# A graph-attention and expert kernel on one core: five edits around the edge loop, from the cut schedule to the select's operand order

## The chip, the cores and the metric

The kernel runs on one core of a Trainium2 chip. The core has five engines, each with its own instruction stream, which meet only through semaphores: TensorE (PE) for matrix products, VectorE (DVE), ScalarE (ACT), GpSimd (POOL), which here issues the indirect DMAs, and SyncE (SP), which issues most other DMAs. The metric is the device time of one execution in microseconds. Before the change it is 2209.78 us, the median of three runs (2209.67 to 2213.99).

## The reference

The input is x, 6250 nodes of 256 values, with 100000 directed edges sorted by target. First comes a graph attention layer, then a mixture of experts, each added to its input:

```
h = (layernorm(x) @ W.T).reshape(n, 8, 32)
alpha = sum(h[src]*a_src) + sum(h[dst]*a_dst) + sum(relu(edge_attr @ edge_W.T + edge_b) * h[dst])
alpha = where(alpha >= 0, alpha, 0.2*alpha)
ex = exp(alpha - segment_max(alpha, dst)[dst])
out = segment_sum(h[src] * ex/segment_sum(ex, dst)[dst], dst) + bias ;  x = x + out
x = x + sum over the top 2 of 8 experts of weight * (gelu(norm(x) @ W1 + b1) @ W2 + b2)
```

## The kernel before

Five functions run one after the other: `prepare`, `edges`, `attend`, `route`, `experts`. The change touches the first two.

**prepare.** Nodes are 49 tiles of 128, in seven groups of seven. For each tile DVE normalises, PE transposes (L356), ACT copies the transpose out of PSUM (L291), PE multiplies by W (L363), ACT copies the product to SBUF (L295). The products go to a table in HBM, `h_tab`, one DMA per group, and the last of them releases POOL's gathers of the next stage. Beside this, twelve indirect DMAs (L208) bring edge lists in "slots", one slot being a pair of 128-edge tiles, and the edge attributes are split into three bf16 pieces: ACT makes the first (L310, `first_part`) and the second (L314, `second_part`), DVE the remainders (L486, `without_first`) and the third (L491, `third_part`). This is done for four groups g of 128 slots. `FIRST[g]` is the tile at which `first_part(g)` stands in ACT's stream, and the other parts stand at fixed distances behind it. `first_part` waits for all twelve indirect DMAs. `first_cut` and `second_cut` are the counts that DVE waits for.

**edges.** 440 slots in 55 chunks of eight, one step t of a loop written out per slot. On each engine the order inside a step is the order of the code. In a step DVE makes `product` (L904, for the logits of the newest slot), `message` (L912, rows of a slot that lies 17 steps back, times their weights) and `take_sums` (L924). Once in each chunk it also makes the running maxima of the chunk (`logits`, `tile_ends`, `chain_tiles`, `shift`, `fall_factors`, `node_scale`), and twice `select` (two instructions at L895), which turns 1024 target numbers into a 0/1 matrix in place. PE makes `expand` (L811), `aggregate` (L832, the scatter by target), `reduce` (L822) and `encode` (L797), and once in each chunk some small products, among them `factors` (L856) and `to_rows` (L862). `to_rows` writes the PSUM bank that the messages of the chunk before read, so it waits for the last of those messages. ACT makes the relu (L710), the one-hot matrices (L717, L719), copies (L704), and in steps 3 to 10 clears the accumulator (`clear_sums`, L729). POOL issues two indirect DMAs per slot (L645) that gather the source rows into a ring of 20 slots.

Of the kernel before, what the change touches and what calls it, by code (L numbers as in the profile page):

```python
# [118 lines left out]
def prepare(nc, c, d):  # L119

    with ExitStack() as ctx:
# [51 lines left out]
        values = [ea_rows[:, g, :].rearrange("p (k f e) -> p f k e", k=U, f=EF + 1)[:, 0:EF] for g in range(SG)]  # L173
        FIRST = [22 + 5 * g for g in range(SG)]
        first_cut, second_cut = (1, 3, 5, 7), (2, 4, 6, 8)
        assert 2 * EF * UE + PW <= 2 * GT * IN
# [89 lines left out]
        def _(act):  # L266
# [51 lines left out]
            for i in range(GROUPS):  # L318
                for k in range(GT):
                    for g in range(SG):  # L320
                        if i * GT + k == FIRST[g]:
                            first_part(g)
                        if i * GT + k == FIRST[g] + 5:
                            second_part(g)
# [66 lines left out]
        def _(dve):  # L391
# [139 lines left out]
            for i in range(1, GROUPS):  # L531
                deviations(i)
                for k in range(GT):
                    for g in range(SG):
                        if i * GT + k == FIRST[g] + 13:
                            third_part(g)
                        if i * GT + k == FIRST[g] + 8:
                            without_first(g)
                    normalise(i, k)
                    if i + 1 < GROUPS:  # L540
                        statistics(i + 1, k)
# [22 lines left out]
def edges(nc, c, d):  # L564
# [6 lines left out]
    with ExitStack() as ctx:  # L571
# [127 lines left out]
        def _(act):  # L699
# [20 lines left out]

            def clear_sums(k):

                if k == 0:
                    act.wait_ge(c.lists_stored, 16 * SG)
                    act.wait_ge(c.links_stored, 32)
                    act.wait_ge(c.rel_stored, 16)
                    act.wait_ge(ends_listed, 2)
                n = ACC_WORDS // CS
                nc.scalar.activation(acc[:, k * n:(k + 1) * n], c.ones[:, 0:1].to_broadcast([P, n]), ACT.Copy, scale=0.0).then_inc(cleared, 1)  # L729

            def first_edge(ch):
# [30 lines left out]
            for t in range(STEPS):  # L762
# [19 lines left out]
                for ch in due(t, 8):  # L782
                    exponent(ch)
                if 3 <= t < 3 + CS:
                    clear_sums(t - 3)

        @block.tensor
        def _(pe):
# [64 lines left out]
            def factors(ch):  # L853
                pe.wait_ge(joined, 2 * ch + 1)
                pe.wait_ge(diag_made, ch + 1)
                nc.tensor.matmul(ps[:, SM, 0:H], c.ones[0:H, :], diag, start=True, stop=True).then_inc(factored, 1)  # L856
# [32 lines left out]
        def _(dve):  # L889
            def select(half):  # L890

                dve.wait_ge(rel_loaded[half % OT], (half // OT + 1) * 16)
                for u in range(0, 4, 2):
                    part = oht[:, half % OT, u * UE:(u + 2) * UE].rearrange("p (a b) -> p b a", a=2)
                    last = nc.vector.tensor_scalar(part, part, c.iota_p[:, :], None, ALU.is_equal)  # L895
                last.then_inc(oht_made, 1)
# [9 lines left out]
            def message(a):  # L906

                if a % CS == 0:
                    dve.wait_ge(ex_made, a // CS + 1)
                part = rows[:, a % RING, :, 0:HD].rearrange("p k (h f) -> p k h f", h=H)  # L910
                weights = ps[:, EX, a % CS * U * H:(a % CS + 1) * U * H].rearrange("p (k h) -> p k h", h=H)
                nc.vector.tensor_tensor(part, part, weights.unsqueeze(3).to_broadcast([P, U, H, D]), ALU.mult).then_inc(msg_made, 1)  # L912

# [92 lines left out]
            for t in range(STEPS):  # L1006
# [15 lines left out]
                for ch in due(t, 6):  # L1022
                    chain_tiles(ch)
                for ch in due(t, 7):
                    fall_factors(ch)
                    shift(ch)
                for ch in due(t, 8):
                    node_scale(ch)
                if t % CS == 0 and CS <= t < SLOTS:
                    select(t // CS * 2 + 1)  # L1030
# [753 lines left out]
```

## Time and profile before

| what | us |
|---|---|
| median of three runs | 2209.78 |
| the profiled execution, its own time | 2209.78 |
| its span | 2208.0 |
| stretch of `prepare` | 0 to 82 |
| stretch of `edges` | 82 to about 1250 |
| busy PE / DVE / ACT / POOL over the span | 2079.3 / 1574.6 / 1278.6 / 1306.8 |

The times of one stretch are read from the trace of one execution. The page's first and second parts say which engine is busy where: up to about 1250 us both PE and DVE stand at nine tenths or more in nearly every slice, behind it PE alone. "Idle before" in a row is the time that the engine stood still ahead of that instruction, with the engine or DMA that ended the wait. Neighbouring DVE instructions overlap a little, so what one of them costs is the distance from its start to the start of the next, which is less than its own duration.

### The profile page before, as it was taken

The numbers are of one execution on the slowest core, as the hardware profiler recorded it, in microseconds if no ns is written. First come the engines' busy times: TensorE is split into PE (matmuls) and PEld (weight loads), VectorE is DVE, ScalarE is ACT, GpSimd is POOL, SyncE is SP. The second block draws the span as 40 slices with busy tenths as digits, with TensorE's granted clock in tenths as the row PEclk, the third lists the DMA queues.
The fourth block names the chain that finished last, engine by engine and source line by source line (L and its number), as shares of the span: only waits on it lengthen the run. The fifth ranks groups of instructions, "written<-read, shape, count | busy, mean of one in ns | idle before, by whom it ended". The sixth has DMA issues, their size and how long they took to land. (4 is left out here: it accounts for less than half of the span.)

```text
span 2208.0 us, 40886 instructions
## 1 busy us (share of the span) xinstructions
PE 2079.3 (94%) x11567; PEld 1603.9 (73%) x11568; DVE 1574.6 (71%) x3782; ACT 1278.6 (58%) x3507; POOL 1306.8 (59%) x1434
## 2 busy tenths in 40 slices
PE   7799999999999999999999686899999999999997
PEld 5566666666666666666666486898888888888886
DVE  8589999999999999999999997444433434334442
ACT  4688778778777787787787565333222332233222
POOL 2377777777777777777777100355555555555554
PEclk9999999999999999999999856999999999999999
DMA  8755555555556556556555787222222222222221
GB/s 255 229 168 176 168 165 177 169 166 176 167 167 176 165 169 177 160 172 177 155 174 158 272 275 133 48 33 33 36 35 34 33 33 34 38 33 33 33 36 27
DMA packets 164044, 279.60 MB, mean 127 GB/s; under 512 B 36736, under 2 KB 115361, under 8 KB 163778
## 3 DMA queue, kind: packets, MB, share of 16 engines
q0 software_dynamic: 66720, 149.75, 28.4%
q1 hardware_dynamic: 88618, 121.01, 17.3%
q10 hardware_dynamic: 8568, 7.25, 1.0%
q8 instruction: 56, 0.92, 0.2%
q14 instruction: 82, 0.67, 0.1%
HBM read 240.94 MB, written 36.97 MB: 126 GB/s over the span
## 5 line engine op out<-in xcount | busy, mean ns | idle before, releaser
L645 POOL DMA_INDIRECT arena<-h_tab,src x880 | 872.3, 991 | 311.8 <-issue 242.5
L1610 ACT ACTIVATE arena<-psum,arena 128x128 f32<-128x128 f32 x840 | 239.4, 368 | 558.4 <-PE psum L1550 558.4
L832 PE MATMUL psum<-arena 128*128 128x264 f32 x1760 | 485.3, 399 | 0.8 <-DVE arena L924 0.4
L811 PE MATMUL psum<-arena 128*128 128x256 f32 x1760 | 477.8, 395 | 1.1 <-ACT arena L704 0.6
L1550 PEld LDWEIGHTS psum<-arena 128*128 128x128 f32 x3360 | 385.2, 192 | 45.0 <-DVE arena L1633 25.9
L1550 PE MATMUL psum<-arena 128*128 128x128 f32 x3360 | 403.4, 278 | 8.6 <-DVE arena L1633 6.5
L1584 PE MATMUL psum<-arena 128*128 x1680 | 384.4, 382 | 0.8 <-issue 0.2
L811 PEld LDWEIGHTS psum<-arena 128*128 128x128 f32 x1760 | 317.7, 190 | 91.4 <-issue 52.8
L832 PEld LDWEIGHTS psum<-arena 128*128 128x128 f32 x1760 | 311.5, 189 | 94.9 <-issue 44.9
L904 DVE SCALAR_TENSOR_TENSOR arena<-arena,a_dst,psum 128x512 f32<-128x512 f32 x440 | 323.3, 735 | 39.8 <-PE psum L811 32.1
L1584 PEld LDWEIGHTS psum<-arena 128*128 128x128 f32 x1680 | 310.9, 190 | 46.8 <-issue 6.2
L717 ACT ACTIVATE arena<-iota_row,nrel 128x128 f32<-128x128 f32 x880 | 304.6, 395 | 0.0
L912 DVE TENSOR_TENSOR arena<-arena,psum 128x512 f32<-128x512 f32 x440 | 299.0, 680 | 0.6 <-ACT arena L756 0.6
L1663 DVE TENSOR_TENSOR arena<-psum,arena 128x256 f32<-128x256 f32 x105 | 44.7, 425 | 318.6 <-DMA arena<-gates,idx 315.8
L1500 POOL TENSOR_TENSOR gate<-ones 1x1 f32<-1x1 f32 x210 | 94.1, 448 | 280.6 <-DVE arena L1665 278.1
L719 ACT ACTIVATE arena<-arena,ones 128x256 f32<-128x256 f32 x440 | 223.7, 508 | 14.3
L710 ACT ACTIVATE arena<-psum 128x1024 f32<-128x1024 f32 x220 | 222.1, 1009 | 7.1 <-PE psum L797 7.1
L1521 POOL DMA_INDIRECT out_rows<-arena,idx x105 | 181.6, 1730 | 53.2 <-issue 27.0
L924 DVE TENSOR_TENSOR arena<-arena,psum 128x264 f32 x440 | 186.4, 424 | 28.9 <-PE psum L832 20.8
L704 ACT COPY arena<-arena 128x256 f32 x440 | 174.3, 397 | 3.9 <-issue 2.3
L895 DVE TENSOR_SCALAR arena<-arena,iota_p 128x512 f32<-128x512 f32 x220 | 148.1, 756 | 6.7 <-DMA arena<-rel_list 6.7
L1627 DVE COPY arena<-arena 128x1024 f32 x210 | 139.6, 706 | 0.0
(225 smaller groups left out, 1940.0 us busy)
## 6 DMA issues: line engine op xcount, KB each, us to landing
arena<-rel_list SPq DMA_DIRECT2D x110, 512.0 KB
arena<-in_W SPq DMA_DIRECT2D x16, 1024.0 KB, 12.9
arena<-h_tab,src POOLq DMA_INDIRECT x880
arena<-ea_slots SPq DMA_DIRECT2D x440, 27.0 KB
arena<-in_x SPq DMA_DIRECT2D x12, 896.0 KB, 8.7
h_tab<-arena SPq DMA_DIRECT2D x6, 924.0 KB, 6.3
out_rows<-arena SPq DMA_DIRECT2D x5, 896.0 KB, 5.3
xn<-arena ACTq DMA_DIRECT2D x5, 896.0 KB, 6.8
```

Of the source, the lines that this page charges most:

```text
L645: pool.indirect_dma_start(rows[:, s % RING, k, :], None, d.h_tab[:, :], bass.IndirectOffsetOnAxis(ap=c.src[:, s * U + k:s * U + k + 1], ax ...
L710: nc.scalar.activation(renc[:, g % RENC, :, :], ps[:, ENC:ENC + 2, :], ACT.Relu).then_inc(relu_done, 1)
L717: nc.scalar.activation(oh[:, a % OH, k, :], c.iota_row[:, :], ACT.Square, bias=c.nrel[:, a * U + k:a * U + k + 1]).then_inc(square_made, 1)
L719: nc.scalar.activation(oh[:, a % OH, :, :], oh[:, a % OH, :, :], ACT.Relu, bias=c.ones[:, 0:1], scale=-1.0).then_inc(oh_made, 1)
L811: last = nc.tensor.matmul(ps[:, HDT + x, y * UE:(y + 1) * UE], hj[:, (s // 2 * 2 + y) % HJ, x * P:(x + 1) * P], oht[:, half % OT, (u + y) ...
L832: last = nc.tensor.matmul(ps[:, AGG + a % 2, 0:HS], oh[:, a % OH, k, :], rows[:, a % RING, k, :], start=(k == 0), stop=(k == U - 1))
L904: nc.vector.scalar_tensor_tensor(part, part, c.a_dst[:, x:x + 1], ps[:, HDT + x, :], ALU.add, ALU.mult).then_inc(prod_made, 1)
L912: nc.vector.tensor_tensor(part, part, weights.unsqueeze(3).to_broadcast([P, U, H, D]), ALU.mult).then_inc(msg_made, 1)
L924: nc.vector.tensor_tensor(a_j, a_j, ps[:, AGG + a % 2, 0:HS], ALU.add).then_inc(acc_made, 1)
L1550: last = nc.tensor.matmul(ps[:, UP + 2 * b + h // 4, h % 4 * P:(h % 4 + 1) * P], w_now[:, b, m, h * P:(h + 1) * P], xT[:, b, m * P:(m + 1) ...
L1584: last = nc.tensor.matmul(ps[:, DOWN + b, 0:IN], hT[:, b, h * P:(h + 1) * P], w2[:, ds(e_now * (HC * IN) + h * IN, IN)], start=(h == 0), s ...
L1610: last = nc.scalar.activation(hT[:, b, h * P:(h + 1) * P], ps[:, UP + 2 * b + n, h % 4 * P:(h % 4 + 1) * P], ACT.Gelu, bias=b1_now[:, b, h ...
```

## The change

Five edits:

- The cut schedule of `prepare`: `first_part` at tiles 16, 22, 28, 34 in place of 22, 27, 32, 37, the other parts at distances 7, 9 and 15 in place of 5, 8 and 13.
- `clear_sums` goes from ACT (steps 3 to 10) to DVE (steps 8 to 15), as a memset.
- `select` reads and writes its operand in order of address, where it alternated between its two halves.
- `message` is two instructions of 256 columns in place of one of 512.
- `shift` stands ahead of `fall_factors` on DVE, and PE's `factors` waits for the end of `shift`, where it waited for its first instruction.

```
-        FIRST = [22 + 5 * g for g in range(SG)]
-        first_cut, second_cut = (1, 3, 5, 7), (2, 4, 6, 8)
+        FIRST = [16 + 6 * g for g in range(SG)]
+        first_cut, second_cut = (1, 2, 4, 6), (3, 5, 7, 8)
...
-                        if i * GT + k == FIRST[g] + 5:
+                        if i * GT + k == FIRST[g] + 7:
                             second_part(g)
...
-                        if i * GT + k == FIRST[g] + 13:
+                        if i * GT + k == FIRST[g] + 15:
                             third_part(g)
-                        if i * GT + k == FIRST[g] + 8:
+                        if i * GT + k == FIRST[g] + 9:
                             without_first(g)
...
             def factors(ch):
-                pe.wait_ge(joined, 2 * ch + 1)
+                pe.wait_ge(shifted, ch + 1)
...
                 for u in range(0, 4, 2):
-                    part = oht[:, half % OT, u * UE:(u + 2) * UE].rearrange("p (a b) -> p b a", a=2)
+                    part = oht[:, half % OT, u * UE:(u + 2) * UE]
                     last = nc.vector.tensor_scalar(part, part, c.iota_p[:, :], None, ALU.is_equal)
...
-                part = rows[:, a % RING, :, 0:HD].rearrange("p k (h f) -> p k h f", h=H)
-                weights = ps[:, EX, a % CS * U * H:(a % CS + 1) * U * H].rearrange("p (k h) -> p k h", h=H)
-                nc.vector.tensor_tensor(part, part, weights.unsqueeze(3).to_broadcast([P, U, H, D]), ALU.mult).then_inc(msg_made, 1)
+                part = rows[:, a % RING, :, :]
+                for k in range(U):
+                    by_head = part[:, k, 0:HD].rearrange("p (h f) -> p h f", h=H)
+                    last = nc.vector.tensor_tensor(by_head, by_head, ps[:, EX, (a % CS * U + k) * H:(a % CS * U + k + 1) * H].unsqueeze(2).to_broadcast([P, H, D]), ALU.mult)
+                last.then_inc(msg_made, 1)
...
-                nc.scalar.activation(acc[:, k * n:(k + 1) * n], c.ones[:, 0:1].to_broadcast([P, n]), ACT.Copy, scale=0.0).then_inc(cleared, 1)
+                nc.vector.memset(acc[:, k * n:(k + 1) * n], 0.0).then_inc(cleared, 1)
...
-                if 3 <= t < 3 + CS:
-                    clear_sums(t - 3)
...
                 for ch in due(t, 7):
+                    shift(ch)
                     fall_factors(ch)
-                    shift(ch)
                 for ch in due(t, 8):
                     node_scale(ch)
+                if CS <= t < 2 * CS:
+                    clear_sums(t - CS)
```

ACT's stream in `prepare`, before, around the first cut (L310). L291 and L295 are the two copies of one tile, L286 the square root of a group:

```order
L291 COPY arena<-psum 128x256 [waits p_h,p_xT]
L295 COPY arena<-psum 128x264 [waits p_h]
L286 ACTIVATE arena<-arena,eps 128x7 [waits p_var]
L310 CAST arena<-arena 128x768 [waits p_xn,p_tilegat]
L291 COPY arena<-psum 128x256 [waits p_h,p_xT]
L295 COPY arena<-psum 128x264 [waits p_h]
```

The same engine after the change. This L286 is that of the group before, so the first cut stands here six tiles earlier:

```order
L286 ACTIVATE arena<-arena,eps 128x7 [waits p_var]
L291 COPY arena<-psum 128x256 [waits p_h,p_xT]
L295 COPY arena<-psum 128x264 [waits p_h]
L310 CAST arena<-arena 128x768 [waits p_xn,p_tilegat]
L291 COPY arena<-psum 128x256 [waits p_h,p_xT]
L295 COPY arena<-psum 128x264 [waits p_h]
```

L310, which waits for the indirect DMAs (`p_tilegat`), now stands ahead of the copies of tiles 17 to 22, which stood ahead of it.

DVE's stream at the start of `edges`, before, steps 9 to 13. L904 is `product`, L933 and L937 are `logits`:

```order
L904 SCALAR_TENSOR_TENSOR arena<-arena,a_dst,psum 128x512 [waits g_hd,g_relu] x3
L933 TENSOR_TENSOR arena<-psum,arena 128x128 [waits g_gat1,g_gat0,g_back]
L937 SCALAR_TENSOR_TENSOR arena<-arena 128x128 [waits g_alpha]
L904 SCALAR_TENSOR_TENSOR arena<-arena,a_dst,psum 128x512 [waits g_hd,g_relu]
L895 TENSOR_SCALAR arena<-arena,iota_p 128x256x2 [waits g_rel1]
L895 TENSOR_SCALAR arena<-arena,iota_p 128x256x2
L904 SCALAR_TENSOR_TENSOR arena<-arena,a_dst,psum 128x512 [waits g_hd,g_relu]
```

The same steps after the change, with the lines that the functions now have (L892 `product`, L912 `clear_sums`, L883 `select`):

```order
L892 SCALAR_TENSOR_TENSOR arena<-arena,a_dst,psum 128x512 [waits g_hd,g_relu]
L912 MEMSET arena 128x1617
L892 SCALAR_TENSOR_TENSOR arena<-arena,a_dst,psum 128x512 [waits g_hd,g_relu]
L912 MEMSET arena 128x1617
L892 SCALAR_TENSOR_TENSOR arena<-arena,a_dst,psum 128x512 [waits g_hd,g_relu]
L933 TENSOR_TENSOR arena<-psum,arena 128x128 [waits g_gat1,g_gat0,g_back]
L937 SCALAR_TENSOR_TENSOR arena<-arena 128x128 [waits g_alpha]
L912 MEMSET arena 128x1617
L892 SCALAR_TENSOR_TENSOR arena<-arena,a_dst,psum 128x512 [waits g_hd,g_relu]
L912 MEMSET arena 128x1617
L883 TENSOR_SCALAR arena<-arena,iota_p 128x512 [waits g_rel1]
L883 TENSOR_SCALAR arena<-arena,iota_p 128x512
```

A memset now stands behind the product of every step from 8 to 15.

DVE's stream in steps 7 and 8 of a chunk, before (L981 is `fall_factors`, L970 to L976 are `shift`):

```order
L912 TENSOR_TENSOR arena<-arena,psum 128x2x256
L924 ISA [waits g_acc,g_agg]
L924 TENSOR_TENSOR arena<-arena,psum 128x264
L981 SCALAR_TENSOR_TENSOR arena<-ident,arena 8x8 [waits g_factor]
L970 TENSOR_TENSOR arena<-psum,tile_mask 128x32 [waits g_spread]
L973 TENSOR_REDUCE arena<-arena 128x2 [waits g_joined]
L942 SCALAR_TENSOR_TENSOR arena<-arena 128x128 [waits g_joined]
L944 SCALAR_TENSOR_TENSOR arena<-arena 128x128 [waits g_scanned]
L976 TENSOR_TENSOR arena<-arena 128x128 [waits g_scanned]
L904 SCALAR_TENSOR_TENSOR arena<-arena,a_dst,psum 128x512 [waits g_hd,g_relu]
```

And after, where `message` is L901:

```order
L901 TENSOR_TENSOR arena<-arena,psum 128x256 x2
L924 ISA [waits g_acc,g_agg]
L924 TENSOR_TENSOR arena<-arena,psum 128x264
L970 TENSOR_TENSOR arena<-psum,tile_mask 128x32 [waits g_spread]
L973 TENSOR_REDUCE arena<-arena 128x2 [waits g_joined]
L942 SCALAR_TENSOR_TENSOR arena<-arena 128x128 [waits g_joined]
L944 SCALAR_TENSOR_TENSOR arena<-arena 128x128 [waits g_scanned]
L976 TENSOR_TENSOR arena<-arena 128x128 [waits g_scanned]
L981 SCALAR_TENSOR_TENSOR arena<-ident,arena 8x8 [waits g_factor]
L892 SCALAR_TENSOR_TENSOR arena<-arena,a_dst,psum 128x512 [waits g_hd,g_relu]
```

`fall_factors` (L981), on which PE's `factors` waits, has moved behind the five instructions of `shift`.

## Rows read from the trace of the kernel before

**Rows 1.** Busy time by stretch: stretch, PE, PEld, DVE, ACT, POOL, clock, DMA.

```profile
82.00:1250.00 1168.00, 1129.00 (x5500) 753.32 (x5500) 1074.11 (x2491) 920.74 (x2331) 872.65 (x883) 0.99 0.59 172
```

**Rows 2.** DVE in order of time, one chunk of edges: start, duration, instruction, idle.

```profile
605.15 0.75 DVE L904 SCALAR_TENSOR_TENSOR arena<-arena,a_dst,psum 128x512 f32<-128x512 f32 x1 [0.40 <-PE psum L811]
605.82 0.68 DVE L912 TENSOR_TENSOR arena<-arena,psum 128x512 f32<-128x512 f32 x1
606.41 0.42 DVE L992 TENSOR_TENSOR arena<-arena 128x256 f32 x1
606.75 0.22 DVE L994 TENSOR_TENSOR arena<-arena 128x8 f32 x1
...
609.57 1.28 DVE L895 TENSOR_SCALAR arena<-arena,iota_p 128x512 f32<-128x512 f32 x2
610.66 0.74 DVE L904 SCALAR_TENSOR_TENSOR arena<-arena,a_dst,psum 128x512 f32<-128x512 f32 x1
...
617.13 0.21 DVE L981 SCALAR_TENSOR_TENSOR arena<-ident,arena 8x8 f32<-8x8 f32 x1
...
618.82 0.74 DVE L904 SCALAR_TENSOR_TENSOR arena<-arena,a_dst,psum 128x512 f32<-128x512 f32 x1
619.48 0.68 DVE L912 TENSOR_TENSOR arena<-arena,psum 128x512 f32<-128x512 f32 x1
620.08 0.42 DVE L924 TENSOR_TENSOR arena<-arena,psum 128x264 f32 x1
```

**Rows 3.** PE in order of time, at the end of that chunk.

```profile
618.48 0.38 PE L856 MATMUL psum<-arena,ones 8*128 8x8 f32 x2
618.80 1.16 PE L832 MATMUL psum<-arena 128*128 128x264 f32 x4
620.31 0.30 PE L862 MATMUL psum<-ident,arena 128*128 128x128 f32 x1 [0.35 <-DVE arena L912]
```

**Rows 4.** The page's part 5, POOL's gathers: busy and mean ns, idle.

```profile
L645 POOL DMA_INDIRECT arena<-h_tab,src x880 | 872.3, 991 | 311.8 <-issue 242.5
```

**Rows 5.** POOL in order of time, in that chunk.

```profile
608.02 0.94 POOL L645 DMA_INDIRECT arena<-h_tab,src  x1 [0.30 <-issue]
609.27 1.71 POOL L645 DMA_INDIRECT arena<-h_tab,src  x1 [0.30 <-issue]
```

**Rows 6.** ACT in order of time, in prepare.

```profile
38.70 0.38 ACT L295 COPY arena<-psum 128x264 f32<-128x264 f32 x1 [0.27 <-PE psum L363]
...
46.05 0.83 ACT L310 CAST arena<-arena 128x768 bf16<-128x768 f32 x1
```

**Rows 7.** DVE in order of time, in prepare.

```profile
46.05 1.22 DVE L470 TENSOR_TENSOR arena<-arena 128x1024 f32<-128x1024 int32 x1 [2.28 <-DMA arena<-in_ea_rows,arena]
```

**Rows 8.** PE in order of time, in prepare.

```profile
39.82 1.06 PE L363 MATMUL psum<-arena 128*128 128x264 f32 x4
...
40.94 1.06 PE L363 MATMUL psum<-arena 128*128 128x264 f32 x4
...
47.21 1.16 PE L363 MATMUL psum<-arena 128*128 128x264 f32 x4 [0.55 <-ACT arena L291]
...
68.18 1.16 PE L363 MATMUL psum<-arena 128*128 128x264 f32 x4 [0.88 <-ACT arena L291]
```

**Rows 9.** Busy time by stretch, as Rows 1, between prepare and edges.

```profile
81.00:84.50 3.50, 0.00 (x0) 0.00 (x0) 0.17 (x3) 0.76 (x3) 0.48 (x1) 1.00 0.69 219
85.00:95.00 10.00, 7.08 (x18) 4.00 (x18) 4.29 (x9) 3.44 (x7) 7.55 (x8) 0.50 0.84 225
```

**Rows 10.** Groups by line, 0 to 150 us, small DVE forms: busy us, mean ns, idle.

```profile
L421 DVE MEMSET arena<- 128x1536 bf16 x1 | 1.3, 1338 | 0.3 <-issue 0.3
...
L424 DVE TENSOR_SCALAR tri<-iota_row,iota_p 128x128 f32<-128x128 f32 x1 | 0.3, 275 | 0.0
...
L434 DVE TENSOR_SCALAR tile_mask<-iota_row,arena 128x16 f32<-128x16 f32 x1 | 0.2, 227 | 0.0
```

**Rows 11.** DVE in order of time, start of edges.

```profile
108.42 0.75 DVE L904 SCALAR_TENSOR_TENSOR arena<-arena,a_dst,psum 128x512 f32<-128x512 f32 x1 [0.32 <-PE psum L811]
111.82 0.75 DVE L904 SCALAR_TENSOR_TENSOR arena<-arena,a_dst,psum 128x512 f32<-128x512 f32 x1 [2.65 <-ACT arena L710]
...
113.49 0.75 DVE L904 SCALAR_TENSOR_TENSOR arena<-arena,a_dst,psum 128x512 f32<-128x512 f32 x1 [0.40 <-PE psum L811]
```

More of the change, by code:

```diff
@@ L719, in one_hot @@
                 nc.scalar.activation(oh[:, a % OH, :, :], oh[:, a % OH, :, :], ACT.Relu, bias=c.ones[:, 0:1], scale=-1.0).then_inc(oh_made, 1)
[L721 to L728, printed above, removed]
-                nc.scalar.activation(acc[:, k * n:(k + 1) * n], c.ones[:, 0:1].to_broadcast([P, n]), ACT.Copy, scale=0.0).then_inc(cleared, 1)
             def first_edge(ch):
@@ L909, in message, with clear_sums @@
                     dve.wait_ge(ex_made, a // CS + 1)
-                part = rows[:, a % RING, :, 0:HD].rearrange("p k (h f) -> p k h f", h=H)
-                weights = ps[:, EX, a % CS * U * H:(a % CS + 1) * U * H].rearrange("p (k h) -> p k h", h=H)
-                nc.vector.tensor_tensor(part, part, weights.unsqueeze(3).to_broadcast([P, U, H, D]), ALU.mult).then_inc(msg_made, 1)
+                part = rows[:, a % RING, :, :]
[3 more added lines that the diff above has]
+                last.then_inc(msg_made, 1)
+            def clear_sums(k):
+                if k == 0:
+                    dve.wait_ge(c.lists_stored, 16 * SG)
+                    dve.wait_ge(c.links_stored, 32)
+                    dve.wait_ge(c.rel_stored, 16)
+                    dve.wait_ge(ends_listed, 2)
+                n = ACC_WORDS // CS
+                nc.vector.memset(acc[:, k * n:(k + 1) * n], 0.0).then_inc(cleared, 1)
             def take_sums(a, js):
```

## The prediction

> **What bounds the kernel now.** I read the page's first two parts, then the busy times by stretch, then one chunk of `edges` in order of time on DVE, PE and POOL. The five edits lie in `prepare` and `edges`. What follows them is untouched and starts when they end, so a shift of that end goes into the time whole. In `edges` PE is busy for 1129 of 1168 us and DVE for 1074 [rows 1]. Neither has room to hide much. The reader is to see in the chunk at 600 us how the two share the bound. DVE waits for PE at 605.15, then never again until 620 [rows 2]. PE waits for DVE once, at `to_rows` (L862, 620.31), released by the `message` that starts at 619.48 [rows 2, 3]. So a chunk of about 20.8 us is a relay: 15.0 us set by DVE (605.15 to 620.16), then 5.8 us set by PE, which is packed with products there.
>
> POOL looks like a third bound. Its 880 calls never stand still longer than the 0.30 us between two of them [rows 4, 5], and 880 x (0.99 + 0.30) = 1135 us is nearly the whole stage. But a call alone takes 0.94 us and most do; the long ones (1.71 us at 609.27) begin as a `select` begins at 609.57 [rows 2, 5]. Sixteen calls at 0.94 + 0.30 are 19.8 us, a microsecond short of the chunk, so POOL is stretched by `select` and would otherwise be ahead.
>
> **1. The cut schedule.** The first `first_part` waits for all twelve indirect DMAs. They land at 46.05: DVE's L470 waits for the same and starts then, and so does the cut [rows 6, 7]. ACT now reaches the cut behind the copy that starts at 38.70, so at 39.0, and stands for 7 us. PE's product of tile 16 starts at 39.82 and that of tile 17, at 40.94 before [rows 8], needs the copy behind the cut, so it starts near 47.2, as the product of tile 23 did. A tile takes 40.94 - 39.82 = 1.11 us [rows 8]. Six of them are lost: 6.7 us. I take back 1 us: the store of the third group no longer competes with the landing, and cuts that stood two on one tile (a PE wait of 0.88 [rows 8]) now stand on neighbours. One thing is added. Between the stages PE stands still and the granted clock is 0.50, the 1.2 GHz level, from 85 to 95 us, after 1.00 to 84.5 [rows 9]. The new wait is 6.2 us long against 7.3 there. If it too is followed by the low level for some 7 us, another 3.4 us go. I take 1.3. Term: 6.7 - 1.0 + 1.3 = **+7 us**, bounds +3 and +10. What would hide it is ACT's slack, and that ends at tile 17.
>
> **2. The memsets.** One of 1536 columns takes 1338 ns [rows 10], so 1617 take 1.41, or 1.35 from start to start. Eight are 10.8 us on DVE. The first is hidden in the wait for the next target list. The other seven, 9.4 us, meet DVE idle times of 0.32, 2.65 and 0.40 us in these steps [rows 11], 3.4 in all, and three shorter selects give 1.0. PE, and with it the first exponent and the first message, wait behind them. Term: **+5 us**. ACT loses eight instructions of 1.5 us, which end one of these waits earlier, but the attribute and target DMAs hold the steps up to 8 back anyhow. Bounds: 0 if all is hidden, +8 if no idle time is used.
>
> **3. The message.** One of 512 columns costs 620.08 - 619.48 = 0.60 us from start to start. One of 256 costs 606.75 - 606.41 = 0.34 [rows 2], or 0.33 if I allow for rounding. Two cost 0.07 more. DVE's stretch of the relay holds six messages: **+0.40 us** a chunk. Bounds: 0, and 0.96 where the two don't overlap (2 x 0.42 - 0.68 = 0.16 each). By the Trainium skill (VectorE: DVE Perf Modes, The TRN2 errata) an instruction with a PSUM source costs 120 cycles beside its columns, 0.125 us for the second half. By that the term were 0.75. The rows of 0.34 and 0.60 speak for the smaller price.
>
> **4. The select.** Two instructions cost 610.66 - 609.57 = 1.09 us [rows 2], 0.545 each. In order of address the nearest forms are 227 ns for 16 columns and 275 for 128 [rows 10], 0.43 ns a column, so some 440 to 475 for 512, and 0.085 less from start to start: 0.36 to 0.39. I take 0.365. One pair stands in DVE's stretch (609.57), the other near 620.5, where PE sets the pace. So **-0.36 us** a chunk. Bounds: 0, and -0.41 (0.34 each, as 256 columns of L992).
>
> **5. Order of shift and factors.** `fall_factors` starts at 617.13 now and would start behind `shift`, near 618.7 [rows 2]. PE's L856 then starts at about 619.04 in place of 618.48, and L832 and L862 behind it 0.56 later. L862 has 0.35 us of waiting to spend [rows 3] and L832 some slack ahead of it, so little is left: **+0.08 us**, bounds 0 and 0.2. ACT's exponent comes 0.14 us earlier, which nobody waits for.
>
> **6. The lock between select and gather.** The call at 609.27 is stretched by 0.77 us [rows 5]. Shorter selects stretch POOL less, which gains nothing while POOL is ahead. But POOL's phase against DVE moves, and a select that has to wait for a call is now as likely to fall into DVE's stretch. Value **+0.12 us**, bounds 0 and 0.25. The Trainium skill (SBUF — State Buffer, SBUF: two separate sides) says that VectorE in a mode with two ports and GpSimd hold the shared pair for a whole instruction and exclude each other. The long call agrees. By that a select in order of address must still meet it.
>
> Terms 3 to 6: 0.40 - 0.36 + 0.08 + 0.12 = +0.24 us a chunk, times 53 full chunks = **+13 us**. Sum against the execution profiled, 2209.78 us, which is also the median: 2209.8 + 7 + 5 + 13 = **2235 us**, 1.1% slower.
>
> **The rivals.**
>
> A, POOL is the bound. For it: POOL never waits for the ring. Then only its stretching counts. Its mean call is 0.991 against 0.94, 0.05 x 880 = 44 us, and shorter selects remove about half, 22 us. The memsets are hidden behind the gathers, and `prepare` still costs 7. Time: 2210 - 22 + 7 = 2195, faster. It decides if DVE's waits on PE grow as POOL's calls shrink. Against it: the undisturbed calls of a chunk are 1 us too short.
>
> B, the lock falls into the stretch that sets the chunk. Each pair of selects there waits, and the order costs its bound: 0.40 - 0.36 + 0.2 + 0.25 = 0.49, x 53 = 26. Time 2248.
>
> C, the select doesn't get faster: no term 4. 0.40 + 0.08 + 0.12 = 0.60, x 53 = 32. Time 2254. For it: no row shows a 512-column form with a pointer operand in order of address.
>
> D, the loop doesn't move: 3, 4, 5 and 6 cancel. Only the terms ahead of it stay: 2222.
>
> **How the numbers follow.** Forecast 0.57, D 0.17, B 0.12, A 0.07, C 0.07. The forecast's own range is 2225 to 2246. Toward D and B the range grows to 2215 to 2253, which leaves out A, C and the ends. What a measurement here can tell from no change is 0.2%, 4.4 us. Faster by more has 0.07 (A). Within it 0.05: parts of A and D in which `prepare` and the memsets are mostly hidden. Slower 0.88.
>
> **What would show it.** Right: ACT idle for 7 us ahead of the first cut, released by the indirect DMA; PE's first product behind it near 47.2, with a granted clock below 1.00 after it or not (that decides 1.3 against 3.4); the gathers starting near 91 where they started at 84; the first message 4 to 6 us later than that shift alone; the chunk at 21.0 to 21.1 us; `message` at 0.42 twice; `select` at 0.45 to 0.48 a piece; POOL waiting for `aggregate` to free the ring now and then, and its mean call below 0.99. Wrong: a chunk under 20.8 us (A), a first cut that doesn't wait, or selects still at 0.73 (C). The least certain are term 6, which rests on a phase that I can't compute, and the length of the low clock in term 1.

## The result, and the profile after

The changed kernel takes 2244.9 us (median of four runs, 2243.2 to 2248.2). The kernel before, on the same chip, takes 2210.05. The ratio is 1.0155, with a 95% interval of 1.0138 to 1.0173: slower by 34 us. The prediction said 2235, with a range of 2215 to 2253. So the sign and the range held, and the time lies 10 us above the forecast.

The profiled execution of the changed kernel took 2239.24 us (span 2237.4), which is 5.7 us below its median. The traces are compared by milestones, in us from the start of the span:

| milestone | before | after | difference | added since the last |
|---|---|---|---|---|
| last copy of a product in `prepare` ends | 81.05 | 89.86 | +8.8 | +8.8 |
| first gather of `edges` | 84.02 | 93.17 | +9.1 | +0.3 |
| first `take_sums` starts | 129.5 | 145.8 | +16.3 | +7.1 |
| last `take_sums` ends | 1249.4 | 1273.4 | +24.0 | +7.7 |
| first gelu of `experts` | 1395.8 | 1419.7 | +23.8 | -0.2 |
| end | 2208.0 | 2237.4 | +29.5 | +5.6 |

The four rows with a cost of their own are `prepare`, the start of `edges` (here called start-up), the loop, and, unforeseen, the experts.

**Prepare.** ACT in order of time around the first cut (start, duration, instruction, idle before). L295 and L310 answer to [rows 6]:

```profile
38.72 0.38 ACT L295 COPY arena<-psum 128x264 f32<-128x264 f32 x1 [0.27 <-PE psum L363]
46.23 0.83 ACT L310 CAST arena<-arena 128x768 bf16<-128x768 f32 x1 [7.14 <-DMA arena<-in_ea_rows,arena]
```

And PE's products in `prepare`, which answer to [rows 8]:

```profile
38.73 1.06 PE L363 MATMUL psum<-arena 128*128 128x264 f32 x4
47.39 2.12 PE L363 MATMUL psum<-arena 128*128 128x264 f32 x4 [7.38 <-ACT arena L291]
49.74 1.96 PE L363 MATMUL psum<-arena 128*128 128x264 f32 x4
51.92 1.52 PE L363 MATMUL psum<-arena 128*128 128x264 f32 x4
53.49 1.06 PE L363 MATMUL psum<-arena 128*128 128x264 f32 x4
```

The cut waits 7.14 us for the indirect DMAs, as forecast. PE stands for 7.38 us, and then the same product takes 2.12, 1.96 and 1.52 us before it is back at 1.06: the low clock did follow the wait. The granted clock is 0.50, the 1.2 GHz level, from 44 to 52 us. Its last part, as a stretch (us, PE, PEld, DVE, ACT, POOL, clock, DMA):

```profile
50.00:52.00 2.00, 2.00 (x7) 1.46 (x7) 0.73 (x2) 0.61 (x2) 0.00 (x0) 0.50 0.00 0
```

**The loop.** DVE in one chunk, which answers to [rows 2] (L892 `product`, L901 `message`, L883 `select`, L981 `fall_factors`):

```profile
604.53 0.75 DVE L892 SCALAR_TENSOR_TENSOR arena<-arena,a_dst,psum 128x512 f32<-128x512 f32 x1 [0.40 <-PE psum L799]
605.20 0.74 DVE L901 TENSOR_TENSOR arena<-arena,psum 128x256 f32<-128x256 f32 x2
605.86 0.42 DVE L992 TENSOR_TENSOR arena<-arena 128x256 f32 x1
...
609.02 1.00 DVE L883 TENSOR_SCALAR arena<-arena,iota_p 128x512 f32<-128x512 f32 x2
609.95 0.73 DVE L892 SCALAR_TENSOR_TENSOR arena<-arena,a_dst,psum 128x512 f32<-128x512 f32 x1
...
618.16 0.21 DVE L981 SCALAR_TENSOR_TENSOR arena<-ident,arena 8x8 f32<-8x8 f32 x1
...
618.95 0.73 DVE L901 TENSOR_TENSOR arena<-arena,psum 128x256 f32<-128x256 f32 x2
619.62 0.41 DVE L924 TENSOR_TENSOR arena<-arena,psum 128x264 f32 x1
```

PE at the end of that chunk, which answers to [rows 3] (L844 `factors`, L850 `to_rows`):

```profile
618.51 0.35 PE L844 MATMUL psum<-arena,ones 8*128 8x8 f32 x2 [0.58 <-DVE arena L981]
618.80 1.16 PE L820 MATMUL psum<-arena 128*128 128x264 f32 x4
619.83 0.30 PE L850 MATMUL psum<-ident,arena 128*128 128x128 f32 x1
```

Two messages cost 605.86 - 605.20 = 0.66 us where one cost 0.60. The pair of selects costs 609.95 - 609.02 = 0.93 where it cost 1.09. DVE's stretch, from the product that waited for PE to the `take_sums` behind the last message, is 619.62 - 604.53 = 15.09 us; before, 620.08 - 605.15 = 14.93 [rows 2]. PE's wait has moved from `to_rows` to `factors`. The mean chunk, over 40 of them, is 20.92 us against 20.83: +0.09, not +0.24.

The gathers, in the page's part 5 (busy and mean ns, idle), hardly differ from [rows 4]:

```profile
L645 POOL DMA_INDIRECT arena<-h_tab,src x880 | 873.0, 992 | 330.7 <-issue 249.7
```

### The profile page after: what moved, and what is told of

Its sections match the earlier page's. It is cut to its first block and busy times, and to the rows that moved or that the text cites. A ratio compares the mean times of both kernels' runs of the same rounds, so it can differ in the third digit from the quotient of the medians.

```text
span 2237.4 us, 41327 instructions
## 1 busy us (share of the span) xinstructions
PE 2084.7 (93%) x11567; PEld 1610.7 (72%) x11568; DVE 1579.2 (71%) x4230; ACT 1266.8 (57%) x3499; POOL 1313.9 (59%) x1434
## 5 line engine op out<-in xcount | busy, mean ns | idle before, releaser
L892 DVE SCALAR_TENSOR_TENSOR arena<-arena,a_dst,psum 128x512 f32<-128x512 f32 x440 | 322.4, 733 | 31.5 <-PE psum L799 27.9
L901 DVE TENSOR_TENSOR arena<-arena,psum 128x256 f32<-128x256 f32 x880 | 324.6, 407 | 1.8 <-ACT arena L746 1.8
L1502 POOL TENSOR_TENSOR gate<-ones 1x1 f32<-1x1 f32 x210 | 100.6, 479 | 279.7 <-DVE arena L1667 277.2
L1523 POOL DMA_INDIRECT out_rows<-arena,idx x105 | 188.2, 1792 | 53.2 <-issue 26.9
L1499 POOL DMA_INDIRECT arena<-xn,idx x102 | 109.3, 1072 | 24.6 <-issue 24.2
```

The lines of the kernel that those rows point to most:

```text
L892: nc.vector.scalar_tensor_tensor(part, part, c.a_dst[:, x:x + 1], ps[:, HDT + x, :], ALU.add, ALU.mult).then_inc(prod_made, 1)
L901: last = nc.vector.tensor_tensor(by_head, by_head, ps[:, EX, (a % CS * U + k) * H:(a % CS * U + k + 1) * H].unsqueeze(2).to_broadcast([P, ...
L1523: pool.indirect_dma_start(d.out[:, :], bass.IndirectOffsetOnAxis(ap=c.idx[:, b, 1:2], axis=0), y[:, b, :], None, compute_op=ALU.add).then_ ...
```

## The experiments

Each starts from the kernel before unless it says otherwise. "Alone" means that one edit of the change and nothing else. The ratio is always to the kernel before, run beside it on the same chip.

### The cut schedule alone

```
-        FIRST = [22 + 5 * g for g in range(SG)]
-        first_cut, second_cut = (1, 3, 5, 7), (2, 4, 6, 8)
+        FIRST = [16 + 6 * g for g in range(SG)]
+        first_cut, second_cut = (1, 2, 4, 6), (3, 5, 7, 8)
```

(with the distances 7, 9 and 15)

> Only the cut schedule is changed. Theory: the profile of the changed kernel puts 8.8 us on the end of prepare (7.4 us of PE standing for the copy behind the cut, then products at the 1.2 GHz level up to about 52 us), and nothing later gives it back or adds to it: time 2210 + 9 = 2219, first gather 9 us later, chunk of 20.83 us unchanged. Rival: the late start also costs something in the last stage, where the changed kernel was 5.5 us longer than before with the same code: 2224.

Measured: 2217.74 us, ratio 1.0036 (1.0024 to 1.0048), so 8 us. The last copy ends at 88.63, 7.6 us later. The rest of the kernel only follows, and the rival's 2224 is excluded.

### The same, with PE kept busy through the wait

```
+                    if i * GT + k == 16:
+                        for _ in range(13):
+                            nc.tensor.matmul(ps[:, VAL, 0:HS], c.ident[:, :], rhs_h[:, 0, :], start=True, stop=True)
```

Thirteen products into a bank that nobody reads stand behind tile 16's.

> The cut schedule alone, and 13 products of 264 columns into a PSUM bank that nobody reads, behind the product of tile 16, so that PE works through most of its wait. Theory: the low clock that followed the wait was worth 3 us; with PE at work the granted clock stays at 1.00 from 47 to 57 us and prepare ends 3 us earlier than with the cut schedule alone: 2216. Rival (the loss is the six tiles alone): same time as with the cut schedule alone, within 1 us.

Measured: 2216.87 us, ratio 1.0030 (1.0017 to 1.0043). The time doesn't tell the two apart (one microsecond lies within both intervals), the traces do. Stretches around the wait (stretch, us, PE, PEld, DVE, ACT, POOL, clock, DMA), with the cuts alone:

```profile
44.00:47.20 3.20, 0.00 (x0) 0.00 (x0) 0.21 (x1) 1.08 (x3) 0.00 (x0) 0.50 1.07 370
47.30:50.00 2.70, 2.70 (x7) 2.14 (x8) 1.43 (x4) 0.99 (x4) 0.00 (x0) 0.50 0.19 60
50.00:52.00 2.00, 2.00 (x10) 1.60 (x9) 1.28 (x4) 0.90 (x3) 0.00 (x0) 0.89 0.00 0
```

and with the filling:

```profile
44.00:47.20 3.20, 1.81 (x10) 1.30 (x8) 0.16 (x1) 1.02 (x3) 0.00 (x0) 1.00 0.75 277
47.30:50.00 2.70, 2.66 (x14) 2.28 (x15) 2.25 (x6) 1.55 (x6) 0.00 (x0) 1.00 0.01 4
```

From 47.3 to 50 us PE gets through 14 instructions in place of 7. The last copy ends at 87.15 against 88.63, and the first gather starts at 90.12 against 91.86 us. So in this pair of traces 1.7 of the cut schedule's 8 us are the low clock, not the 3 that I expected, and the rest is the stall. In the trace of the whole change, with the same code in `prepare`, the clock is still 0.50 from 50 to 52 us, where it is 0.89 here, and the gathers start at 93.17: there the low clock costs 3.1 us by the same comparison.

### The memsets alone

```
-                if 3 <= t < 3 + CS:
-                    clear_sums(t - 3)
...
+                nc.vector.memset(acc[:, k * n:(k + 1) * n], 0.0).then_inc(cleared, 1)
...
+                if CS <= t < 2 * CS:
+                    clear_sums(t - CS)
```

> Only clear_sums moves from ScalarE to VectorE. Theory: the first take_sums comes 6 to 7 us later and the loop keeps that distance: 2216 to 2217. Rival (POOL is the bound of the edge stage, since its queue never stands still): the delay is hidden behind the gathers, 2210.

Measured: 2218.81 us, ratio 1.0040 (1.0028 to 1.0052), so 9 us, above the 6 to 7 that I expected; the rival's 2210 is excluded. The first `take_sums` starts at 139.9 against 129.5 us, and the loop behind it is unchanged (chunk 20.81). DVE at the start of `edges`:

```profile
106.38 0.75 DVE L892 SCALAR_TENSOR_TENSOR arena<-arena,a_dst,psum 128x512 f32<-128x512 f32 x1 [6.18 <-PE psum L799]
107.42 1.41 DVE L910 MEMSET arena<- 128x1617 f32 x1 [0.29 <-issue]
108.74 1.14 DVE L883 TENSOR_SCALAR arena<-arena,iota_p 128x512 f32<-128x512 f32 x2
109.71 0.71 DVE L892 SCALAR_TENSOR_TENSOR arena<-arena,a_dst,psum 128x512 f32<-128x512 f32 x1
110.71 1.41 DVE L910 MEMSET arena<- 128x1617 f32 x1 [0.29 <-issue]
112.03 0.63 DVE L892 SCALAR_TENSOR_TENSOR arena<-arena,a_dst,psum 128x512 f32<-128x512 f32 x1
```

The duration is as computed, 1.41 us. But 0.29 us of idle time stand ahead of every memset, and the instruction ahead of it no longer overlaps. Where a product costs 0.66 us from start to start (619.48 - 618.82 in [rows 2]), product and memset cost 112.03 - 109.71 = 2.32: 1.66 us a memset, not 1.35. And the first was not hidden: the select behind it runs at 108.74 where it ran at 106.32. Of these 2.4 us, 1.3 is a later product (106.38 against 105.10), for which I have no cause, and the rest is the first memset.

The idle time is no fixed gap. Three memsets stand at the start of the kernel before:

```profile
0.96 0.27 DVE L419 MEMSET arena<- 128x256 f32 x1 [0.84 <-PEq L1776]
1.24 0.27 DVE L420 MEMSET arena<- 128x256 f32 x1
1.78 1.34 DVE L421 MEMSET arena<- 128x1536 bf16 x1 [0.27 <-issue]
```

The one of 256 columns follows at once, the one of 1536 behind 0.27 us. From end to end they cost 1.51 - 1.23 = 0.28 and 3.12 - 1.51 = 1.61 us, which is 1.33 / 1280 = 1.04 ns for each further column. The durations alone give (1.34 - 0.27) / 1280 = 0.84. So the idle time grows with the columns and belongs to the price of the memset.

### The message in two pieces, alone

```
-                part = rows[:, a % RING, :, 0:HD].rearrange("p k (h f) -> p k h f", h=H)
...
+                part = rows[:, a % RING, :, :]
+                for k in range(U):
+                    by_head = part[:, k, 0:HD].rearrange("p (h f) -> p h f", h=H)
+                    last = nc.vector.tensor_tensor(by_head, by_head, ps[:, EX, (a % CS * U + k) * H:(a % CS * U + k + 1) * H].unsqueeze(2).to_broadcast([P, H, D]), ALU.mult)
...
```

> Only the message is split in two. Theory: 0.066 us more for each of the six messages in VectorE's part of the chunk, 0.40 us a chunk, 21 us: 2231, chunk 21.2 us. Rival (the split lies in VectorE's slack, as the changed kernel's chunk of only 20.92 us would suggest): 2210 to 2215.

Measured: 2231.17 us, ratio 1.0095 (1.0079 to 1.0110), so 21 us; the chunk is 21.21 against 20.83 us. The rival's 2210 to 2215 is excluded. The forecast for this term, 0.40 us in 53 chunks, was 21.

### The select in order of address, alone

```
-                    part = oht[:, half % OT, u * UE:(u + 2) * UE].rearrange("p (a b) -> p b a", a=2)
+                    part = oht[:, half % OT, u * UE:(u + 2) * UE]
```

> Only select reads in order of address. Theory: VectorE's part of a chunk (from its last wait on PE to the message that PE waits for) gets one pair of selects that is 0.16 to 0.30 us shorter, so the chunk goes from 20.83 to 20.55-20.7 us and the time to 2195-2204. Rival A of the prediction (POOL is the bound and only its stretching by selects counts): mean gather call falls from 991 to about 966 ns and the time by some 20 us, to 2190. Rival (the lock takes back what select gains): 2208 to 2211.

Measured: 2199.27 us, ratio 0.9952 (0.9938 to 0.9966), so 11 us faster than before. The chunk is 20.59, the mean gather call 966 ns. Groups by line from 400 to 1200 us, of the kernel before:

```profile
L895 DVE TENSOR_SCALAR arena<-arena,iota_p 128x512 f32<-128x512 f32 x154 | 103.9, 758 | 0.0
```

and of this one:

```profile
L895 DVE TENSOR_SCALAR arena<-arena,iota_p 128x512 f32<-128x512 f32 x156 | 74.8, 520 | 0.0
```

An undisturbed one takes 0.47 to 0.48 us here. The mean of 520 ns holds those that wait for a gather call (about 0.65). The mean gather call is the one that rival A of the prediction asks for, but its 20 us are not gained. POOL is not the bound here, as it now waits for `aggregate` to free the ring (waits from 200 to 1200 us, the longest 1.2; in the kernel before none is longer than the usual 0.3):

```profile
POOL arena L645 <- PE psum L832: 28.0, 56, 1.2
```

### The select as an operation that should not take the lock

```
-                    last = nc.vector.tensor_scalar(part, part, c.iota_p[:, :], None, ALU.is_equal)
+                    last = nc.vector.tensor_tensor(part, part, c.iota_p[:, 0:1].to_broadcast([P, 2 * UE]), ALU.is_equal)
```

(in order of address)

> Select as a compare of two tensors (the partition index read as a second, broadcast tensor), in order of address. Theory of the lock: only a select that VectorE runs over both ports stretches gathers. This form has a tensor on each port and one element per cycle, so it costs 0.60 us from start to start; no gather call is longer than 1.0 us, their mean falls from 991 to about 946 ns, no select waits for one, and the chunk is 2 x 0.05 us longer in VectorE's part, minus nothing: 2212 to 2216. If the gather calls stay long at the selects, two tensor inputs hold the same lock.

Measured: 2212.81 us, ratio 1.0010 (1.0000 to 1.0021). The gathers, in the page's part 5:

```profile
L645 POOL DMA_INDIRECT arena<-h_tab,src x880 | 874.4, 994 | 311.8 <-issue 251.9
```

My theory, that only the two-port form of `select` meets the gathers, fell: the mean call is as before. From 200 to 1200 us 111 calls take over 1.0 us, and 95 of them overlap a select; the longest in the whole stage is 1.47 us, against 1.88 before. The Trainium skill (SBUF — State Buffer, Who interferes with whom) says that a VectorE instruction with two inputs in SBUF contends with a GpSimd instruction that reads SBUF. The gather reads its list from there, and the 994 ns agree.

### The order of shift and factors, alone

```
             def factors(ch):
-                pe.wait_ge(joined, 2 * ch + 1)
+                pe.wait_ge(shifted, ch + 1)
...
                 for ch in due(t, 7):
-                    fall_factors(ch)
                     shift(ch)
+                    fall_factors(ch)
```

> Only shift stands ahead of fall_factors, and PE's factors waits for the end of shift. Theory: PE now stands before factors until fall_factors is done behind shift, aggregate follows 0.5 us later, and to_rows, which had 0.35 us of waiting to spend, comes at nearly the same time: 0 to 0.1 us a chunk, 2210 to 2215. Rival: PE's wait at factors is added to the chunk, 0.5 us each: 2236.

Measured: 2247.28 us, ratio 1.0160 (1.0144 to 1.0176). It is 35 us slower, where I had given this edit 4 us and 11 at most. Waits from 400 to 1200 us (waiting line, releaser: us in total, times, longest):

```profile
DVE arena L933 <- DMA arena<-h_tab,src: 27.0, 26, 2.6
PE psum L856 <- DVE arena L981: 24.8, 37, 0.8
```

and the gathers:

```profile
L645 POOL DMA_INDIRECT arena<-h_tab,src x880 | 918.4, 1044 | 312.0 <-issue 249.8
```

`logits` (L933) now waits for gathered rows, which it never does in the kernel before. The calls take 1044 ns in place of 991. With two to three long ones (1.2, 1.7 and 1.9 us) in a chunk, 880 x (1.044 + 0.30) is 1183 us: POOL has become the bound. The full queue alone doesn't say so, as POOL never waits for longer than 0.3 us in the kernel before either. What says so is the lead. There `logits` (its second instruction, L937) starts 5.9 to 10.0 us after the last call of its chunk has ended, here 3.4 to 6.6 (the first chunk left out), and it waits for the landing. The select is not all that stretches the calls: from 200 to 1200 us 129 of them take over 1.0 us here, and 81 of these overlap a select, against 51 of 57 before.

### The order with short selects

The edit above, and the select in order of address.

> The kernel before with order and select changed, the message left in one piece. Theory 1 (the lock lengthens POOL's calls, short selects cure it): select alone gave 2199, the order adds 0 to 0.1 us a chunk: 2199 to 2206 us, mean gather call 0.96 to 0.98 us, chunk at most 20.7 us. Rival (the order itself costs 0.7 us a chunk through the later PE products, whatever the selects): 2199 + 37 = 2236 us, chunk 21.3 us, mean gather call still 0.97.

Measured: 2205.93 us, ratio 0.9974 (0.9961 to 0.9988). The rival's 2236 is excluded, and theory 1 held at its upper edge. Nothing in `logits` waits for a DMA here, the mean call is 981 ns, and PE's `factors` waits far less (400 to 1200 us):

```profile
PE psum L856 <- DVE arena L981: 6.7, 28, 0.4
```

The order costs 30 us less when the selects are short. It still costs about 5 us, 0.9974 against 0.9952, and the intervals of these two touch.

### The select and the message together

Two of the edits above: select in order of address, message in two pieces.

> Select in order of address and message split, nothing else. Theory (the two terms add in VectorE's part of the chunk): +0.40 - 0.16 to -0.30 us, chunk 20.9 to 21.0, time 2215 to 2222. Rival (the order edit is what sets the chunk of 20.92 us in the changed kernel): without it the chunk falls below 20.83, time under 2210.

Measured: 2222.8 us, ratio 1.0066 (1.0050 to 1.0081). The rival's 2210 is excluded, and the time is just above my 2215 to 2222. Alone they sum to +21 - 11 = +10 us, together they are +15. The short select is worth 6 us on top of the message, not 11.

### The three edits of the loop

Select in order of address, message in two pieces, and `fall_factors` behind `shift`.

> The kernel before with select, message and order changed together: the loop of after without the memsets and the cut schedule. Theory 1 (the lock): the order alone cost 37 us because PE's factors then comes later in every chunk while two to three gather calls per chunk are stretched by selects, so that POOL sets the pace; with selects of half the length that goes, the mean gather call is 0.97 us or less, and the order costs only my 0.08 us a chunk over select and message together: 2223 + 4 = 2227 us (2224 to 2232). Rival (the order's cost has nothing to do with the selects): the 37 us stay, 2223 + 35 = 2258 us, and the chunk is 21.5 us or more. A sum read backwards from after says the same as theory 1: 2244.9 - 7.7 (cut schedule) - 8.6 (memsets) = 2228.6.

Measured: 2223.89 us, ratio 1.0060 (1.0044 to 1.0076), at the lower edge of theory 1; the rival is excluded. The order costs nothing here on top of the other two. One part of the expectation missed: the mean call is 988 ns (991 in the kernel before), not 970 or less. What went are the calls of over 1.6 us: 71 with the order alone, 38 in the kernel before, none here. PE waits at `factors` as it did with the order alone, 0.6 us a time (400 to 1200 us):

```profile
PE psum L856 <- DVE arena L983: 22.8, 39, 0.8
```

So that wait, which was the rival of the order alone, is not what cost the 35 us.

### The change without its cut schedule

After, with the changed lines of the cut schedule set back:

```
-        FIRST = [16 + 6 * g for g in range(SG)]
-        first_cut, second_cut = (1, 2, 4, 6), (3, 5, 7, 8)
+        FIRST = [22 + 5 * g for g in range(SG)]
+        first_cut, second_cut = (1, 3, 5, 7), (2, 4, 6, 8)
```

> After, with the cut schedule of before: the other four edits together. If the parts add, 2244.9 - 7.7 = 2237 us (2234 to 2240), the last take_sums near 1266 us, and the experts' stage as long as before. The stage of the experts was 5.5 us longer in after's profile than in before's, though no edit touches it. If that comes with the four edits (through the time at which stage ends, or where data lies), it is there again here and the end comes 817 us behind the first gelu of the experts; if it was the one execution or the cut schedule, the distance is 812 us again and the time may fall to 2232.

Measured: 2236.71 us, ratio 1.0109 (1.0091 to 1.0126). By the times the cut schedule adds to the rest. In the trace it doesn't: the last `take_sums` ends at 1272.6, not near 1266, only 0.8 us earlier than in after, whose loop happened to run faster (a chunk of 20.92 against 20.98). And the stage of the experts is again long: 818.3 us from its first gelu to the end, against 812.2 in before. Groups by line on POOL, 1500 to 2150 us, of the kernel before (which scatters the experts' rows at L1521):

```profile
L1521 POOL DMA_INDIRECT out_rows<-arena,idx x85 | 147.3, 1733 | 44.7 <-issue 23.6 <-DVE idx L1652 21.2
```

of this one, and in the second fence the wait of PE there (us in total, times, longest):

```profile
L1523 POOL DMA_INDIRECT out_rows<-arena,idx x84 | 151.2, 1800 | 44.2 <-issue 23.0 <-DVE idx L1654 21.2
```

```profile
PE psum L1552 <- DVE arena L1635: 10.7, 39, 1.5
```

and of after, in the same two views:

```profile
L1523 POOL DMA_INDIRECT out_rows<-arena,idx x85 | 153.1, 1801 | 44.7 <-issue 23.6 <-DVE idx L1654 21.2
```

```profile
PE psum L1552 <- DVE arena L1635: 9.3, 35, 1.5
```

In before and in all eleven other experiments the scatter's mean is 1733 or 1734 ns and the experts' stage is at most 815 us long. These two alone have 1800 and 1801, with some 35 to 39 waits of PE for DVE's scaling of rows where before has 13 (3.9 us). The experts' loop has a second rhythm: every second scatter takes 1.89 us where it takes 1.75, and PE waits more often. What throws it into that rhythm isn't shown. The loop's code is the same, and its start alone doesn't decide: with the split message alone the experts start at 1417.7 us, 1.1 us from the 1418.8 of this run, and the mean is 1733. These two are the only kernels with both the memsets and the edits of the loop.

### A version meant to beat both

```
-        first_cut, second_cut = (1, 3, 5, 7), (2, 4, 6, 8)
+        first_cut, second_cut = (1, 2, 4, 6), (3, 5, 7, 8)
...
-                        if i * GT + k == FIRST[g] + 5:
+                        if i * GT + k == FIRST[g] + 6:
                             second_part(g)
```

(with `FIRST` as before, and the select in order of address)

> A version meant to beat both kernels: the kernel before with the select in address order, and with the cuts at tiles 22, 27, 32, 37 as before but the second part at distance 6, so that no two cuts stand on one tile (the first still behind the landing of the indirect DMAs). Theory: select alone gave 2199.3; the pairs of cuts cost PE a wait of 0.88 us each at two or three places [rows 8], which goes: 2197 us (2195 to 2199), last h copy of prepare at 79.5 to 80.5 us in place of 81.05. Rival (the gathers of the edge lists and the DVE remainders set the end, not the pairs): 2199 or a little more, last copy still at 81.

Measured: 2206.42 us, ratio 0.9971 (0.9951 to 0.9990), in twelve executions from 2192.9 to 2221.0. In `prepare` the theory held: the last copy ends at 80.16, 0.9 us earlier than before, and behind the first cuts (50 to 82 us) PE waits 0.5 us for L291 where it waited 1.5. But the time is no better than with the select alone, since the loop of the profiled execution ran at 20.86 us a chunk and not at 20.59. DVE's selects in two of its chunks:

```profile
960.43 0.87 DVE L895 TENSOR_SCALAR arena<-arena,iota_p 128x512 f32<-128x512 f32 x2
961.22 0.74 DVE L904 SCALAR_TENSOR_TENSOR arena<-arena,a_dst,psum 128x512 f32<-128x512 f32 x1
...
970.88 1.04 DVE L895 TENSOR_SCALAR arena<-arena,iota_p 128x512 f32<-128x512 f32 x2
```

The second pair stands in DVE's stretch and waited 0.17 us for a gather call. In this trace the 27 chunks in which that pair is hit take 21.29 us in the mean, the 23 in which it is free 20.50. With the select alone the pair is hit in 10 chunks (21.00) and free in 40 (20.50). So the same program runs at one of two rates, according to how POOL stands to DVE, and that differs from execution to execution. The 0.8 us are far more than the 0.17 of the wait, and in the kernels with the split message it is the other way round (in after, 20.91 hit and 20.98 free). Hit pairs and long chunks go together in the two versions; that one causes the other isn't shown.

## Why the prediction was right, and where it missed

The sum had three terms: +7, +5 and +13. By the runs they are as follows, always as (ratio - 1) x 2210 us, or as a difference of two ratios, and each with an uncertainty of 3 to 5 us.

| term | predicted | measured |
|---|---|---|
| 1, cut schedule | +7 (3 to 10) | +8 alone, +10 on top of all others (1.0155 - 1.0109) |
| 2, memsets | +5 (0 to 8) | +9 alone, +11 on top of the loop's edits (1.0109 - 1.0060), 4 of them in the experts' stage (818.3 against 814.2) |
| 3, message | +21 | +21 alone |
| 4 and 6, select and lock | -19 + 6 = -13 | -11 alone, -6 on top of the message |
| 5, order | +4 (0 to 11) | +35 alone, +5 with the select, -1 with select and message |
| 3 to 6 | +13 | +13 (1.0060) |

**Term 1: the mechanism and the six tiles were right, and the low clock was put too small.** The wait is 7.14 us and released by the DMA that I named. I had numbered the products one too high. The one at 38.73 is tile 16's and the last before the wait; the one at 39.82 [rows 8] is tile 17's, and it waits. The six tiles hold all the same, as the product at 47.39 is tile 17's, and the one at 47.21 in before is tile 23's. With PE kept busy the last copy comes 87.15 - 81.05 = 6.1 us late, where the sum has 6.7 - 1.0 = 5.7. The low clock, which I had put at 1.3 of a possible 3.4, adds 1.7 with the cuts alone and 3.1 in the trace of the change.

**Term 2 is the step that missed.** A memset costs 1.66 us on DVE and not 1.35, because 0.29 us of idle time in front of its row belong to it. That gap stood in a row that I had quoted: `0.3 <-issue 0.3` at the memset of 1536 columns [rows 10]. I took the duration from the row and left its idle time. Seven times 0.31 is 2.2 us, and the first memset, which I had hidden, costs another 1.1. That brings the 5 us to 8.3, or 9.3 where the selects stay long, against 9 measured alone.

**Term 3 was right to the us**, by distances from start to start. The price of a whole fixed part for each instruction, which would have given 0.75 a chunk, is excluded: 0.75 x 53 is 40 us.

**Terms 4 and 6** belong together. Undisturbed selects take 0.47 to 0.48 us each, at the long end of what I had computed, and a free pair costs 0.79 from start to start. So term 4 is 1.09 - 0.79 = 0.30 a chunk and not 0.36. The pair of after costs 0.93 us from start to start, where two free ones cost 0.79 (the pair at 960.43 above, up to the product at 961.22): the 0.14 between them I put down to the lock, and I had put 0.12. This is the one chunk read closely. By the times the two terms are worth 6 to 11 us in place of 13.

**Term 5 was right in this change, and its reasoning was not.** I costed the later PE products against slack in PE, 0 to 0.2 us a chunk. Alone the edit costs 0.66, three times the upper bound, through an engine that the term doesn't speak of: POOL's calls, most of them stretched beside a long select, take so long that the gathers come late. That is rival A's mechanism, which I weighed only as a gain. It didn't show in the change, which shortens the selects too: with them short the order costs 5 us or nothing. My sum priced each edit against the kernel before, and here one edit pays for another.

**The sum of the loop**, +13, agrees with the +13 of the three edits, but this is partly luck. Term 5's error is hidden by term 4, and the loop's part of the traces runs from +7.7 (after) over +10.9 (the change without cuts) to +15.4 (three edits), as the rhythm falls. The chunk itself, 20.92 us, lies below the 21.0 to 21.1 that I had named as a sign. Two more signs missed: the gathers start at 93.17, not near 91, and their mean call is 992 ns, not below 990.

**What was not in the sum at all** is the experts' stage, +5.6 us. The prediction said that what follows is untouched and starts when the two stages end, so that a shift goes into the time whole. The code is untouched, but its loop took another rhythm, for a reason that stays open. The single runs say the same: the loop's three edits, the memsets alone and the cuts alone make 13 + 9 + 8 = 30 us, and 4 are missing to the 34. With the experts' stage the profiled execution adds up: 8.8 + 0.3 + 7.1 + 7.7 - 0.2 + 5.6 = 29.3, against 29.5. The median lies 5.7 us higher still, and where these go no trace shows. The change of 34 us is thus explained to about five.

**The rivals.** B came nearest (2248), but its price in order and lock isn't what was paid: loop and order together are at 13. C is excluded by the selects (0.48), D by the +13. A is excluded for the change, which is slower and in which POOL waits for the ring, but its mechanism is what the order alone shows.

## What to carry to other kernels

Read an instruction's cost from start to start in a row of engine time, and take the idle time in front of it with it: the gap was in the table, a column to the right of the duration. Price an edit also in the company in which it will run, as an edit that costs nothing beside short instructions may cost 35 us beside long ones, and the other way round. Where two engines share a resource in a loop, expect several rhythms of the same program: count the executions (12 for the last version, over 28 us), and don't read one profile for a few tenths of a per cent.

## What the runs showed of the hardware

- A memset on VectorE costs more than the duration in its row, by an idle time in front of it that grows with its columns: none at 256, 0.27 us at 1536, 0.29 us at 1617 (eight of eight). From end to end a further column costs 1.04 ns.
- A comparison with two inputs in SBUF stretches the indirect DMA's call like one with a pointer operand: mean 994 against 991 ns.
- After a stall of PE of 7.3 to 7.4 us the same code ran at the 1.2 GHz level to about 50 us in one trace and past 52 us in another, and the first gather came at 91.86 and 93.17 us. With PE at work through most of the wait the clock stayed at 1.00.
- The experts' loop, with code and data unchanged, ran 0.7% slower (818 in place of 812 us) in two kernels that differ from the others only ahead of it, with the scatter's mean call at 1.80 in place of 1.73 us.
